# Key remainders of the second layer on TensorE and ScalarE instead of VectorE

## The diff under test

For jobs 5, 6 and 7 (`turned_keys`) the key bank stays open after its product. TensorE adds minus the identity times `k_hi` into the same bank, and ScalarE copies the bank with the bias into `k_lo`. Both key products stand one place earlier in TensorE's order: the first ahead of the second batch's first four score banks, the second ahead of the last four. VectorE builds minus the identity once in job 2 and no longer makes these remainders. Room for it comes from a tile that holds two small ones.

```diff
+def turned_keys(j):
+    return PAIRS < j < JOBS
 ...
-        order += [("TM", j, 0)] + score_bursts(j, 1, 0) if j > 0 else []
-        order += [("K", j + 1, 0)] if more else []
+        order += [("TM", j, 0)] if j > 0 else []
+        order += [("K", j + 1, 0)] if turned_keys(j + 1) else []
+        order += score_bursts(j, 1, 0) if j > 0 else []
+        order += [("K", j + 1, 1)] if turned_keys(j + 1) else []
+        order += [("K", j + 1, 0)] if more and not turned_keys(j + 1) else []
         order += score_bursts(j, 1, 1)
-        order += [("K", j + 1, 1)] if two else []
+        order += [("K", j + 1, 1)] if two and not turned_keys(j + 1) else []
 ...
+            def key_rest(j, s):
+                bank = banks[number["K", j, s] % RING]
+                pe.wait_ge(minus_set, 1)
+                pe.wait_ge(k_hi_done, C * (k_bursts_before(j) + s + 1))
+                for c in range(C):
+                    mm = pe.matmul(bank[:, c * T:c * T + T], minus_ident[:], k_hi[:, s, c, :], start=False, stop=True, skip_group_check=True)
+                mm.then_inc(key_rests, 1)
 ...
+                if turned_keys(j + 1):
+                    keys(j + 1, 0)
                 if j > 0:
                     scores(j, 1, 0)
-                if more:
+                if turned_keys(j + 1):
+                    key_rest(j + 1, 0)
+                    keys(j + 1, 1)
+                elif more:
                     keys(j + 1, 0)
                 scores(j, 1, 1)
-                if two:
+                if turned_keys(j + 1):
+                    key_rest(j + 1, 1)
+                if two and not turned_keys(j + 1):
                     keys(j + 1, 1)
 ...
+            def key_lo(j, s):      # ScalarE
+                bank = wait_full(act, "K", j, s)
+                act.wait_ge(key_rests, 2 * (j - PAIRS - 1) + s + 1)
+                for c in range(C):
+                    nc.scalar.activation(k_lo[:, s, c, :], bank[:, c * T:c * T + T], ACT.Identity,
+                                         bias=col(layer(j), V_KB, c)).then_inc(drained("K", j, s) if c == C - 1 else key_rest_half, 1)
 ...
                 if more:
                     key_hi(j + 1, 0)
+                if turned_keys(j + 1):
+                    key_lo(j + 1, 0)
 ...
                 if two:
                     key_hi(j + 1, 1)
+                if turned_keys(j + 1):
+                    key_lo(j + 1, 1)
                 exponentials(j, 0, 0, QUADS * sources(j))
 ...
                 maxima(j, 1, 0)
-                if more and layer(j) == 1:
-                    key_lo(j + 1, 0)
                 maxima(j, 1, 1)
 ...
-                if two:
+                if two and not turned_keys(j + 1):
                     key_lo(j + 1, 1)
```

More of the change, by code:

```diff
@@ L157, in xattn_kernel @@
         neg_max = sb("neg_max", [P, 2, H])
-        neg_maxT = sb("neg_maxT", [H, 2, P], F32R)
+        row_home = sb("row_home", [P, 2, P], F32R)
+        neg_maxT, mask_bias = row_home[0:H], row_home[32:32 + B]
+        minus_ident = sb("minus_ident", [P, P], F32R)
         o_raw = sb("o_raw", [P, 2, QUADS * P])
@@ L194, in xattn_kernel @@
         mask_tmp = gelu_raw[0:B, 1, 0, P:2 * P]
-        mask_bias = sb("mask_bias", [B, 2, P], F32R)
         scale0 = sb("scale0", [P, B])
@@ L220, in xattn_kernel @@
         q_raw_done, q_split = sem("q_raw_done"), sem("q_split")
+        minus_set, key_rests, key_rest_half = sem("minus_set"), sem("key_rests"), sem("key_rest_half")
         k_hi_done, k_lo_half = sem("k_hi_done"), sem("k_lo_half")
@@ L410, in wait_weights, with features @@
                     pe.wait_ge(w_lo_pool, upto - FIRST_L1)
-            def features(name, slot, hi, lo):
+            def features(name, slot, hi, lo, shared=False):
                 bank, full = take_bank(*name)
@@ L417, in features @@
                         a = weight(slot, k, slice(m * P, m * P + P))
-                        mm = product(bank[:, m * T:m * T + T], *a, hi[:, k, :], lo[:, k, :], k == 0, k == C - 1)
+                        mm = product(bank[:, m * T:m * T + T], *a, hi[:, k, :], lo[:, k, :], k == 0 and not (shared and m), k == C - 1, shared)
                 mm.then_inc(full, 1)
@@ L456, in keys @@
                 wait_weights(1 if layer(j) == 0 else FIRST_L1 + WK + 1)
-                features(("K", j, s), 4 * layer(j) + WK, *((in_hi, in_lo) if s else (ctx_hi, ctx_lo)))
+                features(("K", j, s), 4 * layer(j) + WK, *((in_hi, in_lo) if s else (ctx_hi, ctx_lo)), turned_keys(j))
+            def key_rest(j, s):
[5 more added lines that the diff above has]
+                mm.then_inc(key_rests, 1)
             def values(j, s):
@@ L726, in _ @@
                     turn_max(j, 0)
+                if turned_keys(j + 1):
+                    keys(j + 1, 0)
+                if j > 0:
                     scores(j, 1, 0)
-                if more:
+                if turned_keys(j + 1):
+                    key_rest(j + 1, 0)
+                    keys(j + 1, 1)
+                elif more:
                     keys(j + 1, 0)
                 scores(j, 1, 1)
-                if two:
+                if turned_keys(j + 1):
+                    key_rest(j + 1, 1)
+                if two and not turned_keys(j + 1):
                     keys(j + 1, 1)
@@ L1311, in _ @@
                     gelu_parts(j - 2, 3)
+                if j == 2:
+                    nc.vector.tensor_scalar(minus_ident[:], ident_sb[:], -1.0, None, ALU.mult).then_inc(minus_set, 1)
                 if more:
```

## The program it belongs to

```python
q = (latents @ q_w + q_b).reshape(b, k_len, NH, DH)
kv = (concatenate([x, latents], axis=1) @ kv_w + kv_b).reshape(b, p + k_len, NH, DH, 2)
kmat, v = kv[..., 0], kv[..., 1]
attn = softmax(where(mask, einsum('bkhd,bnhd->bhkn', q, kmat) / DH, -inf))
attn_out = einsum('bhkn,bnhd->bkhd', attn, v) @ out_w + out_b + residual
out = gelu(rmsnorm(attn_out, postnorm_w) @ mlp_w1 + mlp_b1) @ mlp_w2 + mlp_b2 + residual
```

## Baseline

| what | value |
|---|---|
| median of 3 runs (lowest to highest) | 304.66 us (303.98 to 305.3) |
| profiled execution, and its span | 306.74 us, 304.9 us |
| TensorE matmuls busy | 281.8 us (92%) x2745 |
| VectorE busy | 213.6 us (70%) x424 |
| ScalarE busy | 185.1 us (61%) x360 |
| GpSimd busy | 113.3 us (37%) x147 |
| mean granted TensorE clock | 0.983 |
| `k_lo` on VectorE | 24 instructions, median 475 ns |
| 215 to 236 us (job 6): PE, DVE, ACT busy | 18.77, 15.96, 13.19 us |

### Profiler output for the unedited kernel

How to read it: one execution, slowest core, us unless ns; L and a number is a source line. 1 busy time by engine, 2 the same in 40 slices (tenths; PEclk the granted TensorE clock), 3 DMA queues, 4 the chain that set the end, 5 groups by cost and what they waited for, 6 DMA issues and landing times.

```text
span 304.9 us, 7275 instructions
## 1 busy us (share of the span) xinstructions
PE 281.8 (92%) x2745; PEld 258.2 (85%) x2745; DVE 213.6 (70%) x424; ACT 185.1 (61%) x360; POOL 113.3 (37%) x147
## 2 busy tenths in 40 slices
PE   4899799879998999999999999999898999989896
PEld 3898598569977998999979998789896899867896
DVE  7888767885687668559864598996885259742653
ACT  4668525862979196728497297964846634675341
POOL 8024455500575154504425134974342502220400
PEclk9999689999999999999999999999998899999999
DMA  6931384239513782582136611367013381010011
GB/s 190 300 134 37 86 224 145 52 77 207 155 46 81 174 260 46 140 209 56 31 83 159 154 37 36 73 186 187 11 37 74 86 217 45 1 38 2 0 37 35
DMA packets 18162, 31.62 MB, mean 104 GB/s; under 512 B 4802, under 2 KB 7498, under 8 KB 18122
## 3 DMA queue, kind: packets, MB, share of 16 engines
q1 hardware_dynamic: 15936, 27.80, 34.5%
q0 software_dynamic: 2016, 3.33, 4.1%
q10 hardware_dynamic: 176, 0.03, 0.1%
HBM read 10.19 MB, written 1.05 MB: 37 GB/s over the span
## 4 chain that ended last, share of the span: by engine, by line
PE 55%; issue 13%; DVE 11%; POOL 7%; ACT 6%; DMA 5%; ACTq 0%; POOLq 0%; DVEq 0%
PE bank L399 24%; PE mlp_bank L399 9%; PE o_bank L533 5%; PE bank L517 5%; DMA q_stack<-neg_maxT 4%; DVE neg_max L1162 4%; PE bank L498 3%; PE bank L436 3%; DVE k_lo L1146 2%; ACT probs L896 2%; PE bank L576 2%; POOL x_sb L1398 1%; POOL q_stack L1423 1%; POOL y_lo L1367 1%; DVE w_lo L1058 1%
## 5 line engine op out<-in xcount | busy, mean ns | idle before, releaser
L1162 DVE TENSOR_REDUCE neg_max<-bank 128x2 f32<-128x512 f32 (+1 forms) x96 | 59.9, 683 | 8.7 <-PE bank L498 8.1
L916 ACT ACTIVATE gelu_raw<-bank,vec 128x256 f32<-128x256 f32 x64 | 26.9, 471 | 50.6 <-PE bank L399 50.1
L896 ACT ACTIVATE probs<-bank 128x512 f32<-128x512 f32 x64 | 33.6, 604 | 10.0 <-PE bank L517 8.2
L517 PE MATMUL bank<-q_stack,k_stack 98*128 98x256 f32 x192 | 32.9, 306 | 6.3 <-DMA q_stack<-neg_maxT 4.4
L399 PE MATMUL bank<-y_hi,w_hi 128*128 128x256 f32 x128 | 37.5, 293 | 0.0
L517 PEld LDWEIGHTS bank<-q_stack,k_stack 98*128 98x128 f32 x192 | 26.5, 199 | 11.9 <-DMA q_stack<-neg_maxT 5.9
L498 PE MATMUL bank<-k_stack,q_stack 97*128 97x128 f32 (+1 forms) x256 | 35.5, 282 | 0.9 <-ACT turned L833 0.4
L399 PE MATMUL bank<-y_lo,w_hi 128*128 128x256 f32 x128 | 36.2, 283 | 0.0
L399 PE MATMUL bank<-y_hi,w_lo 128*128 128x256 f32 x128 | 36.2, 282 | 0.0
L399 PE MATMUL mlp_bank<-w_hi,hid_hi 128*128 128x256 f32 x120 | 34.9, 291 | 1.2 <-DVE hid_lo L1234 1.2
L533 PE MATMUL o_bank<-probs,v_ones 128*32 128x128 f32 x768 | 32.6, 291 | 1.7 <-ACT probs L896 1.2
(11 more groups left out here) (148 smaller groups left out, 741.6 us busy)
## 6 DMA issues: line engine op xcount, KB each, us to landing
w_raw<-weights SPq DMA_DIRECT2D x24, 256.0 KB, 4.8
q_stack<-q_hi SPq DMA_DIRECT2D x48, 128.0 KB, 2.7
k_stack<-k_hi SPq DMA_DIRECT2D x72, 64.0 KB, 2.0
q_stack<-q_lo SPq DMA_DIRECT2D x28, 128.0 KB, 3.1
ctx_raw<-ctxT SPq DMA_DIRECT2D x8, 256.0 KB, 2.7
k_stack<-k_lo SPq DMA_DIRECT2D x28, 64.0 KB
x_sb<-x SPq DMA_DIRECT2D x4, 256.0 KB, 6.4
q_stack<-q_hi POOLq DMA_DIRECT2D x8, 128.0 KB, 3.3
```

The costliest lines, as they stand in the source:

```text
L517: mm = pe.matmul(bank[:, k * T:k * T + T], k_stack[0:MAX_ROW + 1, 0 if s else ctx_slot(j), p, quad // 2, cols], q_stack[0:MAX_ROW + 1, p, ...
L896: nc.scalar.activation(probs[:, m % PT_RING, :], bank[:], ACT.Exp, scale=scale).then_inc(drained("ST", j, b, i), 1)
L916: nc.scalar.activation(gelu_raw[:, i % 2, f, :], bank[:, f * T:f * T + T], ACT.Gelu_apprx_tanh, bias=col(layer(j), V_FCB, 2 * i + f)).then ...
L1162: nc.vector.tensor_reduce(neg_max[:, b, first:first + 2 * heads - 1:2], bank[:].rearrange("p (h n) -> p h n", h=heads), AX.X, ALU.max, neg ...
```

## Forecast, written ahead of the run

It took the row of maxima, gated by TensorE's transpose in three passes, as the bound: 0.2 + 0.8 + 0.2 = +1.2 us, partly taken up by exponentials to about +0.8 us, giving 305.4 us, range 303.2 to 307.2.

## On the chip

Run time went up by 0.95%.

The changed kernel took 309.0 us (median of 20 runs, 305.82 to 313.59), the kernel before 305.38 us (median of 20 runs, 303.32 to 309.72). The ratio is 1.0095, with a 95% interval of 1.0069 to 1.0122: about 2.9 us slower. The ratio leaves out the slow runs, those over 1.5% above the fastest of their kernel (three of twenty on either side); the medians over all runs are 3.6 us apart.

What follows compares the result with a forecast made beforehand.

Steps and rivals of the forecast that it cites:

- The direction: Whole kernel: slower by about 0.8 us, 305.4 us; chance 0.27 for slower by over 0.5%.
- the place: The three passes that prepare the keys of jobs 5, 6 and 7, where TensorE and VectorE take turns.
- VectorE's saving doesn't reach the row whole: Per pass, VectorE loses 2.7 us (two subtractions and a 0.94 us stand), but the row of maxima doesn't gain it all.
- holds the first reduction back by 1.4 us: Second batch: twelve key matmuls now ahead of the scores delay VectorE's first reduction by 1.4 us.
- VectorE's last reduction ends where it did: In the pass shown, VectorE's last score reduction ends at the same point as before the change.
- added work on TensorE delays the transpose that the row needs: Transpose of the maxima: behind 0.5 + 0.4 us more TensorE work, it comes about 0.2 us later.
- freed of 0.4 us of waiting: Credit on TensorE ahead of the transpose of the maxima: 0.4 us of waiting goes, leaving it about 0.2 us later.
- the round trip: Remainder matmuls on TensorE: four add 0.5 us per pass; each remainder waits about 0.2 us for ScalarE's 0.84 us key rounding.
- the 0.9 us forecast: Pass at 182 us: ScalarE rounds weights between query and key, so the first remainder waits near 0.9 us; row slips 0.8 us.
- the slack: Exponentials behind the row take up some of the +1.2 us, leaving about +0.8 us.
- the sum: Row delays over the three passes: 0.2 + 0.8 + 0.2 = +1.2 us, about +0.8 us after the exponentials.

## Afterwards

### Why the prediction was off: 0.8 us slower forecast, 2.9 us measured

The forecast was 305.4 us from 304.66 us, so 0.8 us slower, with a range up to 307.2 us and a chance of 0.27 for slower by over 0.5%. The time was 309.0 us against 305.38 us; the ratio, 1.0095, makes it 2.9 us slower. The direction and the place held; the size didn't.

**The main cause.** The change gives TensorE four remainder matmuls per pass, and ahead of each two a wait for ScalarE's rounding of the key, in a stretch that TensorE's own work filled already. The changed kernel took 1.0095 of the time before. Without the remainder matmuls and waits, all else as changed, it took 0.9981 of it: these two together are the loss. With the matmuls alone, on operands that were ready, it took 1.0017; with TensorE's waits alone 0.9971. Neither gives the loss by itself. The stretch from the first to the second transpose of maxima in the three passes took 22.5 us before, 22.1 us without both, 23.5 us with the matmuls alone, 24.0 us with the waits alone and 26.3 us as changed. So up to 1.8 us over the 22.1 us didn't show in the whole kernel, and 4.1 us did. And the same twelve matmuls in the old order, placed where the rounded key had long been ready, gave 0.9987.

Of the 4.1 us, matmuls and waits each by themselves make 3.2 us. The other 1.0 us comes with the loop that they close between the engines: ScalarE's copy of the remainder waits for TensorE's matmuls, which wait for ScalarE's rounding. Whether the loss of the whole kernel needs this loop, or whether matmuls and waits without it would already be more than the kernel hides, stays open: such a kernel wasn't run. The intervals of the ratios are 0.3 to 0.4% wide on either side, so that the two together cost what neither costs alone is shown, and the split to a tenth of a microsecond is read from single traces only.

**Right: VectorE's saving doesn't reach the row whole.** The forecast said that the key product ahead of the scores holds the first reduction back by 1.4 us; it was 1.45 us. It said that VectorE's last reduction ends where it did; in job 6 it ended 7.46 us behind the first transpose, 7.25 us before. And it said that added work on TensorE delays the transpose that the row needs; with the old order and no subtraction on VectorE, VectorE stood 2.71 us for that transpose. This last part carried the direction. The hold-back didn't: without the remainder matmuls and waits it was still 1.44 us, and the kernel lost nothing.

**Wrong: "freed of 0.4 us of waiting".** The forecast charged each pass 0.5 us of matmuls and 0.4 us of waits and took off 0.4 us for the wait on VectorE's remainder, so that the transpose would come about 0.2 us later. These three terms make 0.5 us; the forecast doesn't say where the other 0.3 us went. And the wait that it took off stood behind the second transpose in TensorE's order, not ahead of it. TensorE in job 6 of the kernel before:

```profile
227.72 0.27 PE L505 MATMUL bank<-ident_sb,neg_max 128*16 128x128 f32 x1
228.41 0.75 PE L517 MATMUL bank<-q_stack,k_stack 98*128 98x256 f32 x4 [0.42 <-DVE k_lo L1146]
```

From transpose to transpose TensorE had sixty matmuls of 0.12 us, 7.2 us, and took 7.28 us in job 4 and 7.40 us in job 6: there was nothing to give back. (In job 5 it took 7.84 us, with a wait for ScalarE's copy of the query, which the new order does away with.) The row came 1.2, 1.5 and 0.8 us later in the three passes (from copy to copy of the row: 7.28, 7.84 and 7.63 us before, 8.45, 9.36 and 8.43 us after), 3.5 us and not 1.2 us.

**Mis-sized: the round trip.** Two remainder matmuls with their wait were put at about 0.45 us; where ScalarE was free they took 0.54 us. TensorE in job 4 of the changed kernel:

```profile
146.16 1.12 PE L517 MATMUL bank<-k_stack,q_stack 97*128 97x256 f32 x8
147.34 0.47 PE L475 MATMUL bank<-k_hi,minus_ident 128*128 128x256 f32 x2
147.66 0.32 PE L409 MATMUL bank<-in_hi,w_hi 128*128 128x256 f32 x1
```

The last of the eight score matmuls started at 147.00 us and the next could have at 147.12 us; the remainder began 0.22 us later, and the next product 0.32 us behind it. In job 5, counted in the same way, the first wait was 0.77 us (0.61 us of it shown as idle by the profile), less than the 0.9 us forecast; but the second was 0.62 us (0.47 us of it shown as idle) and not 0.2 us. The loop makes the second one longer: ScalarE's copy waits 0.72 us for the first matmuls, and the weights and the second rounding behind it slip by as much.

**Wrong place for the slack.** The exponentials behind the row were to take up some of it. They took nearly nothing: from the second transpose to the finished heads the three passes took 27.8 us before and 27.6 us after. 1.6 us were taken up elsewhere: 1.0 us between jobs 5 and 6 (where TensorE had waited 0.4 us for stacked keys, 0.4 us for VectorE and 0.3 us without a cause in the profile) and 0.6 us in job 7.

**Not in the sum: the clock.** At the same mean granted clock of 0.989 the changed kernel's spans average 305.1 us (8 runs). Beside the experiments, at that clock, the kernel before had 303.0 us (11 runs) and, in a second set, 303.5 us (9 runs); without the remainder matmuls and waits it was 302.6 us (3 runs), with the matmuls alone 303.4 us (5 runs), with the waits alone 302.8 us (7 runs). So about 2 us of the loss are there at an equal clock, which agrees with the 1.9 us between a span of 303.8 us of the changed kernel and one of 301.9 us of the kernel before. The rest of the 2.9 us goes with runs at a lower clock: 12 of 20 at 0.983 or less for the changed kernel, 8 of 23 and 9 of 23 for the kernel before. Whether the new matmuls and waits bring these dips or whether the chip had them by chance in that set stays open; with TensorE's waits alone none of 12 runs was below 0.988, with the matmuls alone and with neither 5 of 12 each were at 0.983 or less.

### What to carry to other kernels

An engine freed of work is worth only what the next hand-over can use. Before moving work off it, count the engine that gates the hand-over from gate to gate; if its instructions fill that stretch (here sixty matmuls of 0.12 us in 7.28 us), work added there lengthens it nearly one for one (twelve matmuls of 0.12 us added 1.3 us), and a wait that lies behind the gate is no credit. How much of that the whole kernel shows is another question: here up to 1.8 us over the three passes stayed hidden, and 4.1 us cost about 1%.

Be wary of a round trip, where one engine works on another's result and the other waits for the product, in a stretch that is full already. If a correction needs the round trip, start it where both have other work for its whole length; here the same matmuls, in the old order and where the rounded key had long been ready, cost nothing that could be told (0.9987). (The new order with the matmuls put later wasn't tried.)

Measure a reordering with and without its companion: the same order cost 2.4% where VectorE's subtractions held the ring's banks, and nothing that could be told (0.9981) where no remainders were made at all.

### What was not expected of the hardware

TensorE's granted clock fell to 0.50 behind a wait of 1.63 us in one trace (its second half of job 5 took 12.95 us instead of 8.74 us in job 4) and stayed at 1.00 through one of 1.68 us in another.

The DMA of a job's second row, 8 KB each time, took 2.0 to 3.9 us from issue to landing in jobs 4 to 7 of one trace of the kernel before, while that of the first row took 1.7 us each time. In job 6 it was 3.9 us in the first trace and 3.2 us in the second. Those of jobs 5 and 6 both ran beside the stacking of the next keys, at 2.0 and 3.9 us, so the company alone doesn't explain it; the cause stays open.
